# Seven of the second image's 24 state products on GpSimd in place of three

## The chip, the cores and the metric

The kernel runs on one Trainium2 chip, as the same program on all 8 cores. Each core works on two of the 16 images, and no core waits for another. The metric is the device time in microseconds of the slowest core. A core has five engines that run their own instruction queues in order and meet at semaphores: TensorE (PE in the profile, with its weight loads as PEld), VectorE (DVE), ScalarE (ACT), GpSimd (POOL) and SyncE (SP), which here issues the DMAs.

## The reference

The input is 16 images of 96 channels and 32 x 32 pixels in float32. Four blocks follow one another, each on a group-normalised x, each added to x: a small network per channel that gives a likelihood, a long convolution through a Fourier transform, a selective state-space scan, and an involution of 5 x 5 taps. The change lies in the third block, and it shares its engines with the fourth. Cut to these two:

```python
# third block: d in 192 inner channels, n in 16 states, t in 1024 pixels of an image
delta = softplus(dt_lin + b_dt)
A = -exp(A_log)
def step(h, inp):
    u_t, d_t, B_t, C_t = inp
    dA = exp(d_t[..., None] * A)
    h = dA * h + (d_t * u_t)[..., None] * B_t[:, None, :]
    y_t = einsum('bdn,bn->bd', h, C_t)
    return (h, y_t)
_, ys = lax.scan(step, h0, (u_seq, d_seq, B_seq, C_seq))
y = (ys.transpose(1, 2, 0) + D[None, :, None] * x_conv) * silu(z_gate)
x = x + einsum('bdl,cd->bcl', y, W_out)
# fourth block: 25 taps, 8 heads, filters computed from each pixel
f = einsum('bcij,cf->bijf', gn(x), filt_w).reshape(b, h, w, 5, 5, 8)
out = einsum('bhgklij,bijklh->bhgij', patches, f)
x = x + out
```

## The kernel before

The first two blocks take up to about 205 us and are not touched. `stage_c` then holds the third and fourth blocks for both images.

**The scan.** 192 inner channels times 16 states are 3072 rows of 1024 pixels. They are cut into 24 tiles of 128 rows (8 channels by 16 states), numbered q = 0 to 23. For each tile:

- TensorE spreads delta over the states into one of two PSUM tiles, `delta_rows` 0 and 1, in turn (L1696, "the spread" below), and ScalarE turns it into the decay in place (L1840).
- A DMA loads delta times u into a tile of SBUF, out of a ring of nine (`tile()`, L1436). GpSimd multiplies it with B in four quarters of 128x256 (`inflow`, L1346).
- VectorE runs the scan over the tile (`scan_tile`, L2024).
- The state is multiplied with C (`times_c`, L1368), "the product" below. Where this is VectorE's, the scan writes its state to the PSUM tile, VectorE makes one 128x1024 product right behind the scan, and TensorE may spread tile q+2 only once the product has read the PSUM tile. Where it is GpSimd's, the scan writes over the SBUF tile, GpSimd makes the product in four quarters, and the PSUM tile is free when the scan ends. `POOL_HC` lists which q of each image these are.
- After every three tiles TensorE sums the states into `ysum` (L1581), four steps behind. That also frees three tiles of the ring.

**The turns.** A turn is a loop over q = 0 to 23, written out for every engine, and its code order is the order of the queue. The first turn scans image 0. The second scans image 1 and does the fourth block of image 0 beside it. The last has no scan: it ends image 1. In a step q GpSimd does, in this order, `inflow` of tile q, the product of tile q-2 if it is in `POOL_HC`, and its tap products.

**The taps.** A tap product (`tap_product`, L1304) multiplies shifted pixels with filters. For image 0 there are 25. Taps 1, 3, 5 to 19 and 20 to 24, 15 in all, are GpSimd's, each in four parts of 128x192. The ten others are VectorE's, each one 128x768 instruction with both inputs in SBUF. The table `TAPS_AT` places taps 0 to 19 in the steps 13 to 23 of the second turn, and 20 to 24 behind it. TensorE adds each tap into PSUM (L1677), one step later, in its own queue. The first tap waits for the filters (L2129 on VectorE, the last of four in step 12).

**The end of the scan.** TensorE's queue has there, in this order: taps 15 and 16, the `ysum` of tiles 18 to 20, the spread of tile 23, taps 17 and 18, taps 19 and 20, and the `ysum` of tiles 21 to 23. Behind that last one come VectorE's gating (L2029), the output projection (L1603), a group norm and the 25 taps of image 1, which GpSimd has no part in.

Of the kernel before, what the change touches and what calls it, by code (L numbers as in the profile page):

```python
# [1052 lines left out]

POOL_HC = [(1, 4, 7, 10, 13, 16, 19), (4, 9, 19)]


TAP_ORDER = [(di, dj) for dj in (2, 1, 3, 0, 4) for di in range(K5)]
# [70 lines left out]
def stage_c(nc, env, I, D, out):  # L1130

    with ExitStack() as ctx:
# [103 lines left out]
        def wait(eng, signal, turn, n):  # L1236

            value = signal.at(turn, n)
            if value > 0:
                eng.wait_ge(signal.sem, value)  # L1240
# [19 lines left out]
        def shared(eng, signal, pools, img, q):  # L1260

            mine = q in pools[img]
            eng.wait_ge(signal[mine].sem, sum((n in pools[e]) == mine for e in range(img + 1) for n in range(q + 1 if e == img else NSCAN)))
# [72 lines left out]
        def tile(img, q):  # L1336

            return hs[(img * NSCAN + q) % RING]

        def inflow(eng, engine, b, par, q):  # L1340

            turn, slot = divmod(b * NSCAN + q, RING)
            wait(eng, s_bc, b, s_bc.per)
            eng.wait_ge(s_du[slot], 16 * (turn + 1))
            for part in quarters():
                last = engine.tensor_tensor(tile(b, q)[:, part], tile(b, q)[:, part], bst[par][:, part], ALU.mult)  # L1346
            last.then_inc(s_dbu.sem, 1)
# [5 lines left out]
        def state(img, q):  # L1353

            return tile(img, q) if q in POOL_HC[img] else pd[q % 2]

        def wait_rows_free(eng, img, q):

            if q in POOL_HC[img]:
                wait(eng, s_h, img, q + 1)  # L1360
            else:
                shared(eng, s_hc, POOL_HC, img, q)

        def times_c(eng, engine, img, par, q, k):

            wait(eng, s_h, img, q + 1)
            for part in quarters() if k else (slice(0, L),):
                last = engine.tensor_tensor(tile(img, q)[:, part], state(img, q)[:, part], cst[par][:, part], ALU.mult)  # L1368
            last.then_inc(s_hc[k].sem, 1)
# [126 lines left out]
        def _(t):  # L1496
# [76 lines left out]
            def ysum(b, r):  # L1573

                for i in range(3):
                    shared(t, s_hc, POOL_HC, b, 3 * r + i)
                for h in range(2):
# [323 lines left out]
        def _(p):  # L1901
# [8 lines left out]
            def turn(b, use, front=False, scan=False, tail=False):  # L1910
                par = b % 2
                for q in range(NSCAN):
                    if scan:
                        inflow(p, nc.gpsimd, b, par, q)
                        if q - 2 in POOL_HC[b]:
                            times_c(p, nc.gpsimd, b, par, q - 2, 1)
# [10 lines left out]
        def _(v):  # L1927
# [86 lines left out]
            def turn(b, use, front=False, scan=False, tail=False):  # L2014
# [69 lines left out]
                for q in range(NSCAN):  # L2084
# [12 lines left out]
                    if q < HLAG and tail:  # L2097
                        times_c(v, nc.vector, d, 1 - par, NSCAN + q - HLAG, 0)
                    if q >= HLAG and scan and q - HLAG not in POOL_HC[b]:
                        times_c(v, nc.vector, b, par, q - HLAG, 0)  # L2100
# [261 lines left out]
```

## Time and profile before

| what | value |
|---|---|
| median of 3 runs | 494.32 us (494.06 to 495.14) |
| the profiled execution | 495.07 us |
| span of its slowest core (core 6) | 493.3 us |
| spans of the 8 cores | 489.6 to 493.3 us |
| busy: PE, DVE, ACT, POOL | 370.8, 378.6, 214.6, 204.7 us |
| second turn, first scan to last scan | 323.3 to 436.4 us |

The span is the time from a core's first instruction to its last. The run's time is 1.8 us longer than the span of its slowest core. Busy times are sums over the whole span, and they hide that the engines take turns in being the fullest. A view of one engine in order of time gives for each row its start, its length, the line, and in square brackets the idle time before it and who ended it. A row can merge several instructions ("x4").

### The profile page before, as it was taken

To read this page: it belongs to the slowest core of one execution; us is meant where nothing else is said; L and a number is where in the kernel's file an instruction comes from. 1 tells how busy PE (TensorE), PEld (TensorE's weight loads), DVE (VectorE), ACT (ScalarE), POOL (GpSimd) and SP (SyncE) were. 2 spreads that over 40 slices of the span, in tenths; PEclk is the share of its full clock that TensorE was granted. 3 is DMA by queue.
4 is the path that set the end of the run, shared out by engine and by line. 5 is a ranking of instruction groups with operands and counts; after the bars stand their busy time and mean duration, and the time that the engine had idled before them with its cause. 6 is when DMAs were issued, how large, how long until landed. Compare 5 with 4: busy or idle time off the path is not lost.

```text
span 493.3 us, 4431 instructions; the slowest of 8 cores (489.6 to 493.3 us)
## 1 busy us (share of the span) xinstructions
PE 370.8 (75%) x1354; PEld 160.9 (33%) x1354; DVE 378.6 (77%) x460; ACT 214.6 (44%) x281; POOL 204.7 (42%) x320
## 2 busy tenths in 40 slices
PE   1417999978795987686498853779547998688886
PEld 1107543223231522232133211223124553235543
DVE  3766677778887403959997989879998999844994
ACT  3253688956510526247925883265932222011000
POOL 0461000100100000069589897184766999990000
PEclk9855799979978598595879976557767799799999
DMA  3770051400000001796279582592585962000600
GB/s 84 159 166 6 0 123 38 116 2 0 0 0 0 3 0 27 169 225 155 65 180 237 143 191 53 124 252 73 123 209 141 244 156 52 1 0 23 200 0 32
DMA packets 17344, 46.53 MB, mean 94 GB/s; under 512 B 5115, under 2 KB 6841, under 8 KB 17197
## 3 DMA queue, kind: packets, MB, share of 16 engines
q1 hardware_dynamic: 17321, 46.26, 39.1%
q8 instruction: 11, 0.18, 0.2%
q14 instruction: 12, 0.10, 0.1%
HBM read 30.45 MB, written 2.62 MB: 67 GB/s over the span
## 4 chain that ended last, share of the span: by engine, by line
PE 27%; DVE 24%; issue 6%; ACT 4%; DMA 2%; POOL 2%; SPq 1%; DVEq 0%; ACTq 0%; POOLq 0%
DVE delta_rows L2024 9%; PE spare L1677 6%; PE ysum L1581 4%; PE spare L1531 3%; PE spare L1592 3%; DVE late L1304 3%; PE ysum L1677 3%; DVE late L1368 3%; PE delta_rows L1696 2%; DMA late<-du_scratch 2%; DVE late L2024 1%; ACT delta_rows L1840 1%; DVE early L2049 1%; PE delta_rows L153 1%; DVE early L2055 1%
## 5 line engine op out<-in xcount | busy, mean ns | idle before, releaser
L1346 POOL TENSOR_TENSOR late<-late,early 128x256 f32<-128x256 f32 x192 | 124.5, 682 | 67.5 <-DMA late<-du_scratch 67.5
L1840 ACT ACTIVATE delta_rows<-delta_rows,w_nega 128x1024 f32<-128x1024 f32 x48 | 52.2, 1087 | 111.3 <-PE delta_rows L1696 111.2
L2024 DVE TENSOR_TENSOR_SCAN delta_rows<-delta_rows,late 128x1024 f32<-128x1024 f32 x38 | 86.9, 2288 | 15.5 <-ACT delta_rows L1840 9.3
L1696 PE MATMUL delta_rows<-dstk,w_sel 96*128 96x512 f32 x96 | 45.7, 562 | 40.7 <-DVE late L1368 31.7
L1368 DVE TENSOR_TENSOR late<-delta_rows,early 128x1024 f32<-128x1024 f32 x38 | 46.5, 1224 | 1.2
L1696 PEld LDWEIGHTS delta_rows<-dstk,w_sel 96*128 96x128 f32 x96 | 18.6, 229 | 74.7 <-DVE late L1368 41.1
L1368 POOL TENSOR_TENSOR late<-late,early 128x256 f32<-128x256 f32 x40 | 31.6, 820 | 26.8 <-DVE late L2024 26.8
L1581 PE MATMUL ysum<-late,w_ysel 128*32 128x512 f32 x192 | 42.6, 799 | 0.0
L1677 PE MATMUL spare<-late,w_eye 128*128 128x384 f32 x100 | 37.1, 517 | 4.5 <-POOL late L1304 4.3
L1304 DVE TENSOR_TENSOR late<-late 128x768 f32<-128x768 f32 x35 | 33.2, 990 | 0.0
L769 POOL TENSOR_TENSOR late<-late 96x1 f32<-96x1 f32 x4 | 2.2, 554 | 74.4 <-DVE late L641 74.4
L1304 POOL TENSOR_TENSOR late<-late 128x192 f32<-128x192 f32 x60 | 29.3, 519 | 3.9 <-DVE late L2129 3.9
L589 DVE SCALAR_TENSOR_TENSOR early<-early,late,h 96x512 f32<-96x512 f32 x24 | 17.7, 738 | 16.3 <-ACT early L816 16.2
L902 PE MATMUL h<-early,late 128*96 128x512 f32 x48 | 28.8, 685 | 0.6 <-DVE late L578 0.6
L1677 PE MATMUL ysum<-late,w_eye 128*128 128x384 f32 x76 | 26.0, 493 | 4.0 <-DVE late L2082 4.0
L909 PE MATMUL h<-early,late 96*96 96x512 f32 x48 | 26.7, 638 | 2.6 <-DVE early L589 2.6
L1677 PEld LDWEIGHTS spare<-late,w_eye 128*128 128x128 f32 x100 | 19.7, 201 | 18.0 <-POOL late L1304 5.2
L816 ACT ACTIVATE early<-h,late 96x512 f32<-96x512 f32 x24 | 16.3, 678 | 15.5 <-PE h L902 15.3
L2024 DVE TENSOR_TENSOR_SCAN late<-delta_rows,late 128x1024 f32<-128x1024 f32 x10 | 22.8, 2277 | 0.0
L597 DVE SCALAR_TENSOR_TENSOR late<-t,late,h 96x512 f32<-96x512 f32 x24 | 17.7, 739 | 2.6 <-ACT t L823 2.4
L514 POOL TENSOR_TENSOR late<-late 96x512 f32<-96x512 f32 x2 | 2.5, 1272 | 40.6 <-ACT late L837 40.6
L823 ACT ACTIVATE t<-h,late 96x512 f32<-96x512 f32 x24 | 16.3, 678 | 6.9 <-PE h L909 6.6
(266 smaller groups left out, 637.6 us busy)
## 6 DMA issues: line engine op xcount, KB each, us to landing
late<-du_scratch SPq DMA_DIRECT2D x48, 512.0 KB, 8.7
dstk<-early SPq DMA_DIRECT2D x16, 192.0 KB, 3.9
early<-late SPq DMA_DIRECT2D x21, 128.0 KB, 2.3
late<-late SPq DMA_DIRECT2D x4, 567.0 KB
early<-bc_scratch SPq DMA_DIRECT2D x4, 512.0 KB, 6.7
late<-late SPq DMA_DIRECT2D x4, 504.0 KB, 5.1
du_scratch<-early SPq DMA_DIRECT2D x4, 384.0 KB, 3.4
late<-late SPq DMA_DIRECT2D x2, 697.5 KB, 7.0
```

Of the source, the lines that this page charges most:

```text
L589: nc.vector.scalar_tensor_tensor(out=u2[k % 2][:], in0=t2[k % 2][:], scalar=env["tanh_f"][:, 3 + s:4 + s], in1=h2[k % 2][0:C], op0=ALU.mul ...
L597: nc.vector.scalar_tensor_tensor(out=u3[k % 6][:], in0=t3[k % 2][:], scalar=env["tanh_f"][:, 6 + s:7 + s], in1=h3[k % 2][:], op0=ALU.mult, ...
L902: nc.tensor.matmul(h2[k % 2][0:C], env["w2"][:, s, :], tin[par][side][:, s, half(h)], start=True, stop=True).then_inc(s_h2.sem, 1)
L909: nc.tensor.matmul(h3[k % 2][:], env["w3"][:, s, :], u2[k % 2][:], start=True, stop=True).then_inc(s_h3.sem, 1)
L1304: last = engine.tensor_tensor(tapped[(d * TAPS + n) % NP][:].rearrange("p (s h g) -> p s h g", s=SB, h=HEADS)[:, s:s + rows], xs[:, dj, di ...
L1346: last = engine.tensor_tensor(tile(b, q)[:, part], tile(b, q)[:, part], bst[par][:, part], ALU.mult)
L1368: last = engine.tensor_tensor(tile(img, q)[:, part], state(img, q)[:, part], cst[par][:, part], ALU.mult)
L1581: mm = nc.tensor.matmul(py[p, half(h)], env["ysel"][:, g % 4, :], tile(b, 3 * r + i)[:, half(h)], start=False, stop=(g % 4 == 3))
L1677: mm = nc.tensor.matmul(inv_sum(d, k), env["eye128"][:], tapped[(d * TAPS + n) % NP][:, k * SB * C // 2:(k + 1) * SB * C // 2], start=Fals ...
L1696: mm = nc.tensor.matmul(pd[q % 2][:, half(h)], sel, dstk[j][:, half(h)], start=True, stop=True)
L1840: nc.scalar.activation(pd[q % 2][:], pd[q % 2][:], ACT.Exp, scale=env["nega"][:, c * NG + g:c * NG + g + 1]).then_inc(s_da.sem, 1)
L2024: nc.vector.tensor_tensor_scan(state(img, q)[:], pd[q % 2][:], tile(img, q)[:], 0.0, ALU.mult, ALU.add).then_inc(s_h.sem, 1)
```

## The change

One line changes. `POOL_HC[1]`, the list for the second image, was (4, 9, 19) and becomes the list of the first image. So the products of tiles 1, 7, 10, 13 and 16 go from VectorE to GpSimd, and that of tile 9 goes from GpSimd to VectorE. The scans of these tiles write to SBUF or to PSUM accordingly, and what TensorE's spreads and `ysum` wait for follows.

```diff
-POOL_HC = [(1, 4, 7, 10, 13, 16, 19), (4, 9, 19)]
+POOL_HC = [(1, 4, 7, 10, 13, 16, 19), (1, 4, 7, 10, 13, 16, 19)]
```

GpSimd's queue in the second turn before, from tap 1 (step 13) to tap 11 (step 19). L1304 is a tap, L1346 the inflow of a tile:

```order
L1304 TENSOR_TENSOR late<-late 128x192 x4
L1346 TENSOR_TENSOR late<-late,early 128x256 x4
L1304 TENSOR_TENSOR late<-late 128x192 x4
L1346 TENSOR_TENSOR late<-late,early 128x256 x4
L1304 TENSOR_TENSOR late<-late 128x192 x4
L1346 TENSOR_TENSOR late<-late,early 128x256 x4
L1304 TENSOR_TENSOR late<-late 128x192 x4
L1346 TENSOR_TENSOR late<-late,early 128x256 x4
L1304 TENSOR_TENSOR late<-late 128x192 x4
L1346 TENSOR_TENSOR late<-late,early 128x256 x8
L1304 TENSOR_TENSOR late<-late 128x192 x4
```

The same queue now, from tap 1 to the product of tile 16 (step 18). L1368 is a product:

```order
L1304 TENSOR_TENSOR late<-late 128x192 x4
L1346 TENSOR_TENSOR late<-late,early 128x256 x4
L1304 TENSOR_TENSOR late<-late 128x192 x4
L1346 TENSOR_TENSOR late<-late,early 128x256 x4
L1368 TENSOR_TENSOR late<-late,early 128x256 x4
L1304 TENSOR_TENSOR late<-late 128x192 x4
L1346 TENSOR_TENSOR late<-late,early 128x256 x4
L1304 TENSOR_TENSOR late<-late 128x192 x4
L1346 TENSOR_TENSOR late<-late,early 128x256 x4
L1304 TENSOR_TENSOR late<-late 128x192 x4
L1346 TENSOR_TENSOR late<-late,early 128x256 x4
L1368 TENSOR_TENSOR late<-late,early 128x256 x4
```

Two groups of four products stand between the first tap and tap 11, ahead of all later inflows and taps. The products of tiles 1, 7 and 10 stand ahead of the first tap, and that of tile 9 has left it.

VectorE's queue from the scan of tile 8 to the scan of tile 10 (the listing calls a scan SCALAR_TENSOR_TENSOR, the trace TENSOR_TENSOR_SCAN), with - for before and + for now:

```order
 L2024 SCALAR_TENSOR_TENSOR delta_rows0<-delta_rows0,late 128x1024
 L1368 TENSOR_TENSOR late<-delta_rows0,early 128x1024
-L2024 SCALAR_TENSOR_TENSOR late<-delta_rows1,late 128x1024
+L2024 SCALAR_TENSOR_TENSOR delta_rows1<-delta_rows1,late 128x1024
+L1368 TENSOR_TENSOR late<-delta_rows1,early 128x1024
 L2129 TENSOR_TENSOR late<-spare,w_inside 128x400
-L2024 SCALAR_TENSOR_TENSOR delta_rows0<-delta_rows0,late 128x1024
-L1368 TENSOR_TENSOR late<-delta_rows0,early 128x1024
+L2024 SCALAR_TENSOR_TENSOR late<-delta_rows0,late 128x1024
```

Tile 9 gets its product on VectorE and tile 10 loses it. The products of tiles 1, 7, 13 and 16 go in the same way as that of tile 10.

## Rows read from the trace of the kernel before

**Rows 1.** The page: busy time, share of the span and instructions of each engine.

```profile
PE 370.8 (75%) x1354; PEld 160.9 (33%) x1354; DVE 378.6 (77%) x460; ACT 214.6 (44%) x281; POOL 204.7 (42%) x320
```

**Rows 2.** The page: busy tenths in 40 slices of 12.3 us each.

```profile
DVE  3766677778887403959997989879998999844994
POOL 0461000100100000069589897184766999990000
```

**Rows 3.** Stretches: us, busy by engine, granted clock, DMA share, GB/s.

```profile
core 6: us, PE busy (x) PEld busy (x) DVE busy (x) ACT busy (x) POOL busy (x), PEclk, DMA share, GB/s
425.00:430.30 5.30, 5.24 (x8) 2.53 (x8) 3.57 (x3) 0.00 (x0) 5.30 (x10) 0.52 0.01 3
430.30:438.00 7.70, 7.70 (x34) 3.75 (x33) 4.89 (x4) 2.37 (x2) 7.70 (x16) 1.00 0.00 0
381.94:443.69 61.75, 55.03 (x191) 27.13 (x191) 52.83 (x36) 13.25 (x12) 61.75 (x104) 0.89 0.38 92
```

**Rows 4.** The chain of waits: start, us, what.

```profile
416.41 1.23 POOL late L1304
...
420.58 2.54 POOL late L1368 x3
...
423.56 1.46 POOL late L1304 x3
...
432.89 5.16 PE spare L1677 x16
438.06 1.88 PE ysum L1581 x12
...
439.96 1.23 DVE early L2029
```

**Rows 5.** GpSimd in order of time, 330 to 438 us.

```profile
347.34 4.31 POOL L1368 TENSOR_TENSOR late<-late,early 128x256 f32<-128x256 f32 x4 [8.40 <-DVE late L2024]
...
370.83 2.43 POOL L1368 TENSOR_TENSOR late<-late,early 128x256 f32<-128x256 f32 x4 [4.05 <-DVE late L2024]
373.22 4.81 POOL L1346 TENSOR_TENSOR late<-late,early 128x256 f32<-128x256 f32 x8
...
381.94 1.93 POOL L1304 TENSOR_TENSOR late<-late 128x192 f32<-128x192 f32 x4 [3.90 <-DVE late L2129]
...
385.61 1.35 POOL L1346 TENSOR_TENSOR late<-late,early 128x256 f32<-128x256 f32 x1
...
419.99 3.14 POOL L1368 TENSOR_TENSOR late<-late,early 128x256 f32<-128x256 f32 x4
423.09 1.92 POOL L1304 TENSOR_TENSOR late<-late 128x192 f32<-128x192 f32 x4
...
432.34 11.35 POOL L1304 TENSOR_TENSOR late<-late 128x192 f32<-128x192 f32 x24
```

**Rows 6.** VectorE in order of time.

```profile
312.00 2.29 DVE L2024 TENSOR_TENSOR_SCAN delta_rows<-delta_rows,late 128x1024 f32<-128x1024 f32 x1
314.32 1.23 DVE L1368 TENSOR_TENSOR late<-delta_rows,early 128x1024 f32<-128x1024 f32 x1
315.46 2.29 DVE L2024 TENSOR_TENSOR_SCAN delta_rows<-delta_rows,late 128x1024 f32<-128x1024 f32 x1
...
385.24 1.23 DVE L1304 TENSOR_TENSOR late<-late 128x768 f32<-128x768 f32 x1
...
428.14 2.30 DVE L2024 TENSOR_TENSOR_SCAN delta_rows<-delta_rows,late 128x1024 f32<-128x1024 f32 x1 [1.73 <-POOL late L1346]
```

**Rows 7.** TensorE in order of time.

```profile
331.87 6.65 PE L1603 MATMUL spare<-early,w_wout 96*96 96x512 f32 x8
...
425.06 5.32 PE L1677 MATMUL spare<-late,w_eye 128*128 128x384 f32 x8 [3.55 <-POOL late L1304]
...
441.33 3.65 PE L1603 MATMUL delta_rows<-early,w_wout 96*96 96x512 f32 x8 [1.42 <-DVE early L2029]
```

## The prediction

> **What bounds the kernel now.** I read four views. The page's busy times come first: no engine is full over the whole span, and GpSimd, at 42%, looks like the one with most room [rows 1]. The 40 slices correct that. GpSimd is nearly idle in slices 4 to 17, while in slices 32 to 36 it stands at 9 tenths throughout, beside VectorE's 9, 9, 8, 8 and 4 [rows 2]. So what a product costs there is not set by the share of 42%. The stretches show it exactly: from 381.94 to 443.69 us GpSimd is busy for 61.75 of 61.75 us, TensorE for 55.03, VectorE for 52.83 [rows 3]. That stretch begins with tap 1, for which GpSimd had waited 3.90 us on the filters from VectorE, and ends with tap 24 [rows 5]. The third view is the chain of waits. From 416 us it goes through GpSimd's tap (416.41), product (420.58) and tap (423.56), then through TensorE's additions of taps at 425.06 and 432.89 and the last `ysum` at 438.06, to the gating at 439.96, from which the end of image 1 hangs [rows 4, 7]. Last, one engine at a time: TensorE waits 3.55 us for GpSimd's tap 15 [rows 7], and VectorE waits 1.73 us for an inflow at 428.14 [rows 6]. GpSimd therefore holds the end of the second turn, and has not a microsecond free in the 43 us ahead of it. VectorE holds the part before tap 1.
>
> **The change part by part.** All goes by the profiled execution: span 493.3 us, its time 495.07 us. That is 0.75 us above the median of 494.32, so a difference found on the trace is added to the median.
>
> *VectorE, ahead of tap 1.* A product is 1.23 us long, and from its start to the next scan's 315.46 - 314.32 = 1.14 us pass [rows 6], which is what one is worth in a full queue. Tiles 1 and 7 lose theirs: 2 x 1.14 = 2.3 us. Tile 9 gains one and tile 10 loses one; these cancel. The last filters of step 12 come behind the scan of tile 11, so tap 1 could start 2.3 us earlier, at 379.6 in place of 381.94. What lies beside this on GpSimd: the products of 1, 7 and 10 are added and that of 9 goes, net 2 x 2.39 = 4.8 us (370.83 to 373.22, [rows 5]). It idled 8.40 us ahead of the product of tile 4 and 4.05 + 3.90 us around that of tile 9 [rows 5], so these are hidden. If that cover were gone, as when the product of tile 10 waits for its scan and holds up inflow 13, tap 1 would keep its old time and the gain be 0. The other end is all three removed products counted and tile 9's hidden behind TensorE: 3.4 us. I take 2.3.
>
> *GpSimd, between tap 1 and tap 20.* Products of tiles 13 and 16 are added, and nothing is removed, since that of 19 stays. Behind each, in the same queue, stand all later inflows (for which scans wait) and taps (for which TensorE waits). A product took 2.39 us with nothing against it, 3.14 at 419.99, and 4.31 at 347.34 [rows 5]. The difference has a source. At 385.24 VectorE ran a tap of 1.23 us, and GpSimd's quarter of an inflow that started at 385.61 took 1.35 us, where the eight at 373.22 took 4.81 / 8 = 0.60 each [rows 5, 6]. So each VectorE tap costs GpSimd some 0.75 us, whatever GpSimd is doing then. There are ten such taps before and after, so a new product brings 2.39 us and no blocking of its own. Two: +4.8 us. Were each charged what the one at 419.99 took, it would be +6.3, and at the longest row +8.6; these are the other bounds.
>
> The Trainium skill (SBUF — State Buffer, "Who interferes with whom") says that a VectorE instruction with two SBUF inputs and a GpSimd instruction that reads SBUF exclude each other, the second blocking until the first is done. By that rule the blockings are counted by VectorE's taps, whose number stays, and this term stays at two bare products; it would be the dearer 2 x 3.14 only if every product met a tap that would else have met nothing. The 1.35 us of [rows 5] fits the rule.
>
> *VectorE in that stretch* loses two more products, 2.3 us. It was waiting for GpSimd already at 428.14 [rows 6], so this becomes idle time and is worth nothing. *TensorE's spreads* of tiles 3, 9, 12, 15 and 18 may start a product earlier, that of tile 11 later: it hides in the same wait, since a scan needs the inflow too.
>
> *The end.* The last six taps run 11.35 / 6 = 1.89 us each from 432.34 [rows 5], so tap 20 is ready at 436.1. TensorE adds four taps in 5.16 us before the last `ysum` at 438.06 [rows 4], 1.3 each, so it begins tap 20's at 436.7: 0.6 us of slack. The delay of GpSimd reaches `ysum` less 0 to 0.6 us. It is 0 if TensorE, having waited for tap 15, runs through in the same 13 us as now (425.06 to 438.06). I take 0.2. Tap 23 is done 3 x 1.89 behind tap 20, at 441.8, and its addition stands behind the projection, which ends at 444.98 [rows 7]; both move by about the same, so the 3 us between them stay. What follows 441 us has no GpSimd work and is the same.
>
> *Sum:* -2.3 + 4.8 - 0.2 = +2.3 us. Median 494.32 + 2.3 = **496.6 us**. From the bounds, best -3.4 + 4.8 - 0.6 = +0.8 (495.1), worst 0 + 8.6 = +8.6 (502.9). The rows nearest to each term leave -2.3 + 4.8 - 0.6 = +1.9 to -2.3 + 6.3 = +4.0; with 0.5 us on both sides for the scatter of the runs, 495.7 to 498.8 is the forecast's own range.
>
> **The rivals.**
>
> *Faster: VectorE is what holds the second turn.* VectorE has 77% of the span and nine tenths in most slices of the scans [rows 1, 2]. If GpSimd's products were absorbed, the four products saved would come off whole: 4 x 1.14 = 4.6 us, 489.8 us. The place is steps 13 to 22 of the second turn. It decides if GpSimd has 4.8 us free between tap 1 and tap 20; for it speaks only that VectorE is idle just 1.73 us there at one row. Against it: 61.75 of 61.75 us, and TensorE's wait of 3.55 us [rows 3, 7]. A weaker form, in which part of the blocking of GpSimd also goes because VectorE idles more, would end near 493.
>
> *No difference.* The shift ahead of tap 1 and the two products cancel if each product in the stretch takes the place of blocked time, some 2 x 1.2 us. Since ten VectorE taps meet a GpSimd that is never idle, I see no blocked time to fill. 494.3 us.
>
> *Slower by TensorE's clock.* After its idle time of 3.55 us TensorE is granted 0.52 of 2.4 GHz, its lower level of 1.2 GHz, for the 5.3 us that follow, and all of it behind that [rows 3, 7]. Two taps then take 5.32 us, as long as four at full clock. With GpSimd slower, TensorE has more gaps: it did 55.03 us of work in 61.75, and now waits for more. If the fall comes once more, in the projection behind the last `ysum`, the eight matmuls take 6.65 in place of 3.65 us, as they did at 331.87 [rows 7]: +3.0, 499.6 us. If it holds from tap 17 through the projection the four taps take 2 x 5.32 in place of 5.16, and it is 5.5 + 3.0 more, 505.1. Against it: the wait for tap 15 is as long as now, and from there on GpSimd has the same order of work as now, so TensorE's gaps there stay under 1 us by my count.
>
> **How the numbers follow.** Forecast 0.62; TensorE's clock 0.14; no difference 0.11; faster 0.13. A measurement of this kernel tells some 0.2%, 1 us, from no change: faster is under 493.3, slower above 495.3. The forecast lies above that but for its lowest part, 0.02, and the clock rival wholly; so slower 0.74, same 0.13, faster 0.13. For 8 in 10 the range leaves out the faster rival and the far end of the clock: 494.0 to 500.5 us, which holds the forecast, no difference, and the clock rival's first price.
>
> **What would show it.** Right: in the changed kernel's GpSimd view tap 1 starts near 379.6 us, the stretch from there to tap 24 has no idle time and lasts about 66.5 us in place of 61.75; tap 15 ends near 427.5, tap 20 near 438.6; the last `ysum` starts near 440.4; from the gating to the end the spans agree within 0.5 us. VectorE waits for inflows (L1346) by several us more than 1.7 there, from about tile 17 on. A product of tile 13 or 16 takes 2.4 to 3.2 us. Wrong: GpSimd has idle time between tap 1 and tap 24, or the quarters next to a VectorE tap no longer take 1.3 us, or tap 1 stays at 381.9, or the granted clock from 430 us on falls below 1.0.

## The result, and the profile after

The change makes the kernel slower: 501.02 us (median of 4 runs, 500.65 to 501.36) beside 494.32 us for the kernel before, or +6.7 us. The ratio is 1.0132, with a 95% interval of 1.0112 to 1.0151. Medians and ratios here and below are of fast runs: some runs fell in a slower state of the chip, among them a fourth one of the kernel before at 512.73 us, and are left out. The forecast was +2.3 us and 496.6 us, with a range up to 500.5. The sign was right, and the size was about a third of what came.

The page of the changed kernel (core 2, the slowest) answers to [rows 1, 2]:

```profile
span 498.8 us, 4443 instructions; the slowest of 8 cores (493.8 to 498.8 us)
...
PE 370.5 (74%) x1354; PEld 161.9 (32%) x1354; DVE 377.5 (76%) x456; ACT 214.8 (43%) x281; POOL 215.1 (43%) x336
...
DVE  3775676879876405779988989699998987734994
POOL 0470000000100000087888787293987999990000
```

GpSimd has 16 instructions and 10.4 us more. VectorE has 4 products fewer (4 x 1.23 = 4.9 us), yet its busy time falls by only 1.1 us. Something on VectorE has become longer, and that row is the first clue.

A span is a poor ruler here. The first scan of the second turn starts at 319.5 to 323.8 us on the eight cores before and at 317.1 to 322.6 after, though nothing ahead of it differs. So I read three intervals on each core and take the mean of the eight:

| interval, mean of 8 cores | before | change | difference |
|---|---|---|---|
| first scan of the second turn to tap 1 | 58.49 | 59.31 | +0.8 |
| tap 1 to the last `ysum` | 55.97 | 61.82 | +5.9 |
| last `ysum` to the end of the span | 55.15 | 55.20 | +0.1 |

The three make +6.7 us, as the medians do. The loss lies in the two intervals that the forecast spoke of, and the end is the same, as it said. Each of the two is worse than forecast.

VectorE of the changed kernel, from the first scan of the second turn (columns: start, us, then the instruction and in brackets the idle time before it):

```profile
322.56 2.30 DVE L2024 TENSOR_TENSOR_SCAN delta_rows<-delta_rows,late 128x1024 f32<-128x1024 f32 x1 [4.33 <-POOL late L1346]
...
333.24 2.29 DVE L2024 TENSOR_TENSOR_SCAN delta_rows<-delta_rows,late 128x1024 f32<-128x1024 f32 x1
335.44 6.39 DVE L2049 SCALAR_TENSOR_TENSOR early<-early 96x1024 f32<-96x1024 f32 x1
341.76 1.21 DVE L1368 TENSOR_TENSOR late<-delta_rows,early 128x1024 f32<-128x1024 f32 x1
```

L2049 is the rounding of the softplus, with both inputs in SBUF. It counts as 6.39 us of busy time. Before, it took 2.72 us at the same place, and where GpSimd is idle it takes about 1.2 (experiment 7). The scan just ahead of it, which has one input in PSUM, took 2.29 us as elsewhere, though GpSimd was as busy. What GpSimd does meanwhile:

```profile
324.00 7.20 POOL L1346 TENSOR_TENSOR late<-late,early 128x256 f32<-128x256 f32 x12 [1.47 <-DMA late<-du_scratch]
331.17 2.42 POOL L1368 TENSOR_TENSOR late<-late,early 128x256 f32<-128x256 f32 x4
333.56 7.19 POOL L1346 TENSOR_TENSOR late<-late,early 128x256 f32<-128x256 f32 x12
...
381.95 1.93 POOL L1304 TENSOR_TENSOR late<-late 128x192 f32<-128x192 f32 x4 [1.67 <-DVE late L2129]
...
391.94 2.43 POOL L1368 TENSOR_TENSOR late<-late,early 128x256 f32<-128x256 f32 x4
...
410.01 2.42 POOL L1368 TENSOR_TENSOR late<-late,early 128x256 f32<-128x256 f32 x4
...
427.93 2.64 POOL L1304 TENSOR_TENSOR late<-late 128x192 f32<-128x192 f32 x4
...
437.18 11.36 POOL L1304 TENSOR_TENSOR late<-late 128x192 f32<-128x192 f32 x24
```

Inflows 1 to 6 form one run without a gap from 324.00 to 333.56 + 7.19 = 340.75 us, and the product of tile 1 (331.17) now stands in the middle of it. L2049 ends at 341.83, which is 340.75 + 1.08. Before, the run was 14.36 us long in place of 16.75, and ended at 338.94:

```profile
324.58 14.36 POOL L1346 TENSOR_TENSOR late<-late,early 128x256 f32<-128x256 f32 x24 [1.28 <-DMA late<-du_scratch]
```

L2049 ended at 340.02 there, again 1.08 us behind it. So VectorE seems to wait for the end of GpSimd's whole run, and the product of tile 1 makes that run longer. The experiments test this.

The second interval is GpSimd's, as forecast. These stretches answer to [rows 3] (us, busy time by engine, granted clock, DMA share, GB/s):

```profile
381.95:448.54 66.59, 54.52 (x190) 27.25 (x189) 50.53 (x33) 13.26 (x12) 66.59 (x112) 0.90 0.34 85
430.62:436.04 5.42, 5.42 (x9) 2.52 (x9) 3.02 (x2) 0.00 (x0) 5.42 (x11) 0.50 0.01 3
436.04:443.73 7.69, 7.69 (x32) 3.74 (x31) 4.02 (x3) 2.37 (x2) 7.69 (x16) 0.99 0.00 0
```

GpSimd is busy for 66.59 of 66.59 us, 4.84 more than before. TensorE's clock follows the same course as before, half for the 5.4 us behind its wait and full from there. The chain of waits (start, us, what), which answers to [rows 4]:

```profile
382.43 1.46 POOL late L1304 x3
...
422.47 0.06 POOL late L1346
...
426.13 1.83 POOL late L1368 x3
...
428.40 2.18 POOL late L1304 x3
...
430.62 5.49 PE spare L1677 x8
436.11 1.87 PE ysum L1581 x12
...
438.63 5.16 PE spare L1677 x16
443.80 1.88 PE ysum L1581 x12
...
445.70 1.23 DVE early L2029
```

Its end is that of before. But GpSimd is in it all the way from tap 1 to tap 15, where before it entered only at 416.41, behind TensorE, ScalarE and VectorE's scans.

### The profile page after: what moved, and what is told of

It is laid out like the page before. It is cut to its first block, busy times and chain, and to the rows that moved or that the text cites. A ratio compares the mean times of both kernels' runs of the same rounds, so it can differ in the third digit from the quotient of the medians.

```text
span 498.8 us, 4443 instructions; the slowest of 8 cores (493.8 to 498.8 us)
## 1 busy us (share of the span) xinstructions
PE 370.5 (74%) x1354; PEld 161.9 (32%) x1354; DVE 377.5 (76%) x456; ACT 214.8 (43%) x281; POOL 215.1 (43%) x336
## 4 chain that ended last, share of the span: by engine, by line
PE 20%; POOL 16%; DVE 15%; issue 9%; ACT 4%; DMA 3%; SPq 1%; DVEq 0%; POOLq 0%; ACTq 0%
POOL late L1346 11%; DVE delta_rows L2024 4%; PE spare L1531 3%; PE spare L1592 3%; POOL late L1368 3%; PE spare L1677 3%; POOL late L1304 3%; PE ysum L1677 2%; DVE late L1304 2%; PE ysum L1581 2%; DMA late<-du_scratch 2%; DVE late L1368 1%; PE delta_rows L1696 1%; ACT delta_rows L1840 1%; PE delta_rows L153 1%
## 5 line engine op out<-in xcount | busy, mean ns | idle before, releaser
L1346 POOL TENSOR_TENSOR late<-late,early 128x256 f32<-128x256 f32 x192 | 124.1, 680 | 64.6 <-DMA late<-du_scratch 64.6
L2024 DVE TENSOR_TENSOR_SCAN delta_rows<-delta_rows,late 128x1024 f32<-128x1024 f32 x34 | 77.9, 2290 | 22.2 <-POOL late L1346 11.6
L1696 PE MATMUL delta_rows<-dstk,w_sel 96*128 96x512 f32 x96 | 46.7, 574 | 37.4 <-DVE late L1368 25.4
L1368 POOL TENSOR_TENSOR late<-late,early 128x256 f32<-128x256 f32 x56 | 41.1, 763 | 27.2 <-DVE late L2024 27.2
L1581 PE MATMUL ysum<-late,w_ysel 128*32 128x512 f32 x192 | 41.5, 781 | 1.4 <-issue 1.4
L1368 DVE TENSOR_TENSOR late<-delta_rows,early 128x1024 f32<-128x1024 f32 x34 | 41.6, 1223 | 1.1
L1304 DVE TENSOR_TENSOR late<-late 128x768 f32<-128x768 f32 x35 | 33.2, 990 | 0.0
L2024 DVE TENSOR_TENSOR_SCAN late<-delta_rows,late 128x1024 f32<-128x1024 f32 x14 | 31.9, 2279 | 1.5 <-POOL late L1346 1.5
L1304 POOL TENSOR_TENSOR late<-late 128x192 f32<-128x192 f32 x60 | 30.8, 546 | 1.7 <-DVE late L2129 1.7
```

Source lines behind the costliest of these rows:

```text
L1304: last = engine.tensor_tensor(tapped[(d * TAPS + n) % NP][:].rearrange("p (s h g) -> p s h g", s=SB, h=HEADS)[:, s:s + rows], xs[:, dj, di ...
L1581: mm = nc.tensor.matmul(py[p, half(h)], env["ysel"][:, g % 4, :], tile(b, 3 * r + i)[:, half(h)], start=False, stop=(g % 4 == 3))
L1696: mm = nc.tensor.matmul(pd[q % 2][:, half(h)], sel, dstk[j][:, half(h)], start=True, stop=True)
L2024: nc.vector.tensor_tensor_scan(state(img, q)[:], pd[q % 2][:], tile(img, q)[:], 0.0, ALU.mult, ALU.add).then_inc(s_h.sem, 1)
```

## The experiments

Eleven kernels ran, besides the two. They ran in three groups, each beside the kernel before, whose median was 494.95 us in the first (experiments 1 to 4), 495.08 in the second (6 to 8 and 10) and 494.80 in the third (5, 9 and 11). "Tap 1" below means its distance from the first scan of the second turn, and "stretch" means from tap 1 to the last `ysum`, both as a mean of the eight cores of the profiled execution. The distance scatters: two kernels with the same work ahead of tap 1, the one before and that of experiment 2, have 58.49 and 58.12, so differences under 0.4 us there say nothing. No experiment leaves out work.

**1. The product of tile 1 alone.** The list is (1, 4, 9, 19).

```diff
-POOL_HC = [(1, 4, 7, 10, 13, 16, 19), (4, 9, 19)]
+POOL_HC = [(1, 4, 7, 10, 13, 16, 19), (1, 4, 9, 19)]
```

> POOL_HC[1] = (1, 4, 9, 19): before with only the product of tile 1 moved to GpSimd. Theory (blocked rounding): GpSimd's run of work from inflow 1 on becomes one product, 2.4 us, longer without a gap, VectorE's L2049 of that turn waits for the end of the run and takes about 6.4 us in place of 2.7, tap 1 starts about 61 us after the turn's first scan in place of 58.5, and the time is +2.4 us, about 497. Rival 1 (TensorE's chain of pixels and filters sets tap 1, so that VectorE's gains and losses ahead of it are hidden): tap 1 stays at 58.5 and the time is that of before. Rival 2 (the forecast's step: each product off VectorE ahead of tap 1 is worth 1.14 us): tap 1 at 57.4, the time -1.1 us.

Measured: 496.30 us, ratio 1.0019 (0.9989 to 1.0049). The time alone decides nothing. The profile does: L2049 took 6.31 us in the mean, in place of 2.68, tap 1 moved from 58.49 to 59.90, and the stretch stayed at 55.77. On its slowest core:

```profile
331.75 2.43 POOL L1368 TENSOR_TENSOR late<-late,early 128x256 f32<-128x256 f32 x4
334.13 7.20 POOL L1346 TENSOR_TENSOR late<-late,early 128x256 f32<-128x256 f32 x12
...
336.02 6.40 DVE L2049 SCALAR_TENSOR_TENSOR early<-early 96x1024 f32<-96x1024 f32 x1
```

Taking a product off VectorE makes VectorE later. The scan of tile 4 comes 2.3 us later, and at the scan of tile 10 it is still 2.3. At the scan of tile 11, which waits for filters that come from TensorE, it is 1.4, and that is what reaches tap 1. So 2.4 was right at its source, and my +2.4 for the time was too large because 0.9 us hides in TensorE's chain here. The forecast's step (-1.1) is refuted.

**2. The products of tiles 13 and 16 alone.** The list is (4, 9, 13, 16, 19).

> POOL_HC[1] = (4, 9, 13, 16, 19): before with only the products of tiles 13 and 16 added on GpSimd, those that stand among the taps. Theory: tap 1 stays at 58.5 us after the first scan, from tap 1 to the last ysum 61.8 us in place of 55.9 (two bare products of 2.4, a VectorE tap's blocking of 0.7 that now falls ahead of tap 15, and 0.2 of slow clock behind it), time +5.8 us, about 500.3. Rival (the forecast's sum for this part, GpSimd's queue less TensorE's slack): +4.6 us, about 499.1. Rival (part of it hides, the rest of the loss is elsewhere): under +3.

Measured: 501.25 us, ratio 1.0104 (1.0033 to 1.0176); tap 1 at 58.12, the stretch 61.81. The theory's numbers hold, and the whole +5.8 of the stretch belongs to these two products. The median is 6.3 us above that of the kernel before, but the interval of the ratio runs from 1.6 to 8.7 us. By the intervals of the profile the two cost 5.5 us alone, where the whole change costs 6.7.

**3. The change without its product of tile 1.** The list is (4, 7, 10, 13, 16, 19).

> POOL_HC[1] = (4, 7, 10, 13, 16, 19): the change without its product of tile 1. Theory (blocked rounding): L2049 goes back from 6.4 to 2.7 us, tap 1 starts 57.1 us after the first scan (58.5 less the product of tile 7), tap 1 to the last ysum stays at 61.8, time about 498.9, some 2 us under the change. Rival (TensorE's chain sets tap 1): tap 1 where the change has it, 59.3, the time about 501. Rival (each product off VectorE is worth 1.14 us): the time about 502, for one product fewer is taken off.

Measured: 498.33 us, ratio 1.0056 (1.0030 to 1.0082); L2049 2.68 us, tap 1 at 56.36, the stretch 61.57. The rounding is back at its old length, and tap 1 comes 2.95 us earlier than in the change. The rival, by which TensorE sets tap 1, falls. Tap 1 is also 0.7 us earlier than the 57.1 that I expected: the gain of tile 7 is larger than its row (experiment 9).

**4. A gap in GpSimd's run.** The change, with GpSimd made to wait ahead of inflow 5.

```diff
                 for q in range(NSCAN):
+                    if b == 1 and q == 5 and scan:
+                        wait(p, s_da, b, 5)
                     if scan:
                         inflow(p, nc.gpsimd, b, par, q)
```

> The change with a gap put into GpSimd's run: in the second image's turn GpSimd waits ahead of inflow 5 for the decay of tile 4 (about 338.8 us on the change's clock). Nothing is left out. Theory (VectorE's instruction with two SBUF inputs waits for the end of GpSimd's unbroken run): L2049 starts when inflow 4 is done and takes about 1.6 us in place of 6.4, and L2055 behind it then meets the run of inflows 5 and 6 and is held in its place, so that the time gains only 1 to 2 us, about 499.5. Rival (L2049 is long for another reason, such as ScalarE's logarithm or the du transfer): L2049 stays near 6.4 us and the time at 501 or above.

Measured: 497.37 us, ratio 1.0022 (0.9995 to 1.0048), 3.6 us under the change (4.7 by the intervals), for an idle time of 2.8 us put into GpSimd's queue. L2049 took 1.63 us in place of 6.39, tap 1 came at 54.81 in place of 59.31, and the stretch stayed at 61.61. On the slowest core (lines moved by two, L2051 is the rounding, and L2057 is the old L2055, the step of the softplus that uses its result):

```profile
334.15 2.42 POOL L1346 TENSOR_TENSOR late<-late,early 128x256 f32<-128x256 f32 x4
339.36 5.80 POOL L1346 TENSOR_TENSOR late<-late,early 128x256 f32<-128x256 f32 x8 [2.78 <-ACT delta_rows L1840]
...
335.96 1.70 DVE L2051 SCALAR_TENSOR_TENSOR early<-early 96x1024 f32<-96x1024 f32 x1
...
341.46 1.40 DVE L2057 SCALAR_TENSOR_TENSOR early<-early 96x1024 f32<-96x1024 f32 x1
```

The rounding starts its work when inflow 4 is done. This shows that it is GpSimd's unbroken work which holds it. But my theory also said that L2057 would then be held by the run of inflows 5 and 6, and it was not. It took 1.40 us, and the run took 5.80 us in place of 4.81, so here GpSimd gave way after one instruction. That part of the expectation was wrong, and the gain was larger than the 1 to 2 us I gave.

**5. The gap one inflow later.** The same wait, ahead of inflow 6.

```diff
+                    if b == 1 and q == 6 and scan:
+                        wait(p, s_da, b, 6)
```

> The change with the gap in GpSimd's run put ahead of inflow 6 (waiting for the decay of tile 5) in place of inflow 5. Nothing is left out. Theory (the rounding is held to the end of the unbroken run): it takes one inflow longer than with the first gap, 4.0 us in place of 1.6 and of 6.4 without a gap. Rival (it gets in at some boundary between two inflows anyway, and the first gap helped in another way): 1.6 or 6.4.

Measured: 498.46 us, ratio 1.0073 (1.0047 to 1.0099). On seven of the eight cores the rounding took 3.95 to 4.07 us, as expected. With the gap behind inflow 4, 5 or 6 it takes 1.63, 4.0 and 6.39 us, steps of 2.4, one inflow each. On core 0 it took 1.21 us:

```profile
332.32 5.80 POOL L1346 TENSOR_TENSOR late<-late,early 128x256 f32<-128x256 f32 x8
...
334.02 1.21 DVE L2051 SCALAR_TENSOR_TENSOR early<-early 96x1024 f32<-96x1024 f32 x1
```

There GpSimd gave way, and its run is again 1 us longer for it. The same instruction, in the same program at the same place, was held on seven cores and let in on one.

**6. The rounding later, on the change.** L2049 goes behind the product, the additions of the output projection and the statistics of step 4.

```diff
-                    if scan and q == 4:
+                    if scan and q == 4 and b != 1:
                         rounding(lc, b, 1)
...
                     if scan:
+                        if q == 4 and b == 1:
+                            rounding(lc, b, 1)
                         if q == 4:
                             log1p(lc)
```

> The change with VectorE's rounding (L2049 in the change's lines) of the second image's turn moved within step 4: behind the product, the two additions of the output projection and the statistics, right ahead of L2055. Nothing is left out. Theory (blocked rounding): those four pieces of 3.9 us now run while GpSimd's run lasts, the rounding starts some 1.5 us before the run ends and takes about 2.5 us, L2055 starts about 19.3 us after the turn's first scan in place of 22.9, tap 1 at about 56 in place of 59.3, tap 1 to the last ysum unchanged at 61.8; the time about 497.6, 3.4 us under the change. Rival (TensorE's chain sets tap 1): tap 1 moves by under 1 us and the time stays at 500 or above.

Measured: 497.99 us, ratio 1.0058 (1.0042 to 1.0075), 3.0 us under the change. L2055 starts 18.95 us after the turn's first scan, tap 1 is at 55.73, and the stretch is 61.75: all three as expected.

**7. The rounding later, on the kernel before.**

> The kernel before with the same move of the rounding, and POOL_HC[1] = (4, 9, 19) as it was. Theory: GpSimd's run ends 15.6 us after the first scan, ahead of the rounding's new place at 17.8; it takes 1.1 us in place of 2.7, L2055 starts at 18.9 in place of 20.4, tap 1 at 57.0 in place of 58.5, tap 1 to the last ysum 55.9; time -1.5 us, about 493.3. Rival (what is won ahead of tap 1 hides behind TensorE's chain): no difference.

Measured: 494.24 us, ratio 0.9977 (0.9953 to 1.0001), which is no proof of a gain. In the profile L2049 took 1.17 us in place of 2.68, its price when GpSimd is idle, and tap 1 came at 56.68 in place of 58.49. The kernel before already paid 1.5 us for this wait, in a row that the profile counts as busy.

**8. Three products, none among the taps.** The list is (4, 7, 10).

> POOL_HC[1] = (4, 7, 10): three products on GpSimd as before, all of them ahead of tap 1, none among the taps. Theory (GpSimd's queue sets tap 1 to the last ysum; ahead of tap 1 GpSimd has room): tap 1 at 56.4 us after the first scan, as in the run without tile 1; from tap 1 to the last ysum 55.9 less the product of tile 19 and what VectorE then holds, about 53.8; time -4.3 us, about 490.5. Rival (VectorE or TensorE becomes the bound as soon as GpSimd has a product less): the stretch stays within 0.5 of 55.9 and the time at 492.5 or above.

Measured: 490.72 us, ratio 0.9909 (0.9875 to 0.9943); tap 1 at 56.44, the stretch 53.38. GpSimd's work in the stretch is one product less than before, and 2.6 us go. With no, one and three GpSimd products among the taps the stretch is 53.38, 55.97 and 61.8 us: 2.6 for the first and 2.9 for each of the two others. VectorE now fills the stretch too, 51.81 of 53.36 us (core 3, the slowest; columns as above):

```profile
380.05:433.41 53.36, 48.65 (x174) 24.79 (x172) 51.81 (x35) 13.25 (x12) 53.36 (x88) 0.94 0.45 106
```

**9. Tile 9 in place of tile 10.** The list is (4, 7, 9).

> POOL_HC[1] = (4, 7, 9): tells what the product of tile 7 alone brings ahead of tap 1 against before, and with (4, 7, 10) what tile 10 in place of 9 brings. If each counts as the forecast had it (tile 7 1.14, tile 10 for 9 nothing), tap 1 is at 57.4 us after the first scan and (4, 7, 10) had its 56.4 by chance of the cores. If product 10 brings a microsecond that product 9 does not, since VectorE's queue is what the filters wait for and TensorE's spread of tile 11 hides tile 9's, tap 1 is at 57.4 and that of (4, 7, 10) stays 1 us under it on all cores. Stretch behind it 53.4 either way; time about 491.6.

Measured: 490.47 us, ratio 0.9916 (0.9883 to 0.9949); tap 1 at 56.59, the stretch 53.38. Against (4, 7, 10) neither interval differs by more than 0.15 us, so tile 10 for tile 9 is worth nothing, as the forecast had it. But tap 1 is not at 57.4: tile 7 alone brings 1.9 us. At the scans of tiles 8 and 10 it is 1.26 us, near the 1.14 of [rows 6], and at the scan of tile 11 1.89. The additional 0.6 us come in TensorE's part between them, and I can't say from what. Up to 0.4 of them can be scatter: experiment 2 has that scan 0.36 us ahead of the kernel before with the same work ahead of it.

**10. Four products ahead of the taps, and the rounding later.** The list is (1, 4, 7, 10).

> POOL_HC[1] = (1, 4, 7, 10) with the rounding moved as in the other two. Theory: tap 1 at about 55.5 us after the first scan, the stretch behind it 53.8, time about 489.7. Rival (the product of tile 1 costs more in GpSimd's run than it brings, wherever the rounding stands): slower than the run with (4, 7, 10).

Measured: 489.88 us, ratio 0.9892 (0.9856 to 0.9928); tap 1 at 55.61, the stretch 53.55.

**11. The same without tile 1.** The list is (4, 7, 10), and the rounding is later.

> POOL_HC[1] = (4, 7, 10) with the rounding moved behind the statistics of step 4. Theory: L2055 starts at 19.2 us after the first scan, as in the kernel before with the same move, tap 1 at 56.4 less some 1.2, 55.2, the stretch from tap 1 to the last ysum 53.4; time about 489.6, the same as with (1, 4, 7, 10) within the scatter, for there the product of tile 1 lengthens GpSimd's run by what it spares VectorE. Rival (the product of tile 1 is worth its 1.14 us on VectorE once the rounding stands elsewhere): 1 us slower than that run.

Measured: 489.72 us, ratio 0.9885 (0.9851 to 0.9918); L2049 1.17 us, tap 1 at 55.98, the stretch 53.50. Tap 1 is 0.8 us later than I expected. In time this and the one above are the same within their scatter, 5.1 us under the kernel before and 11.3 under the change. In the profile tile 1 brings at most 0.4 us at tap 1, no more than the scatter, where VectorE's row says 1.14. The rounding takes 2.28 us with it, being held for the rest of GpSimd's longer run, and 1.17 without it, which takes back about what the product spares.

## Why the prediction was wrong

**What bounds the kernel: right.** From tap 1 GpSimd has no idle time, its two added products come off nowhere, and VectorE's wait for inflows grows: 11.6 us over the span in place of 6.2, in these rows of the waits of before and of the change (engine and line, what it waited for: us, times, longest):

```profile
DVE delta_rows L2024 <- POOL late L1346: 6.2, 3, 4.3
```

```profile
DVE delta_rows L2024 <- POOL late L1346: 11.6, 6, 4.3
```

The faster rival and that of no difference fall with it, and TensorE's clock did nothing new, so that rival falls too. One reading was off without bearing on this: in slices 32 to 36 VectorE stands at 9, 9, 9, 8 and 4 [rows 2], and not at 9, 9, 8, 8 and 4.

**VectorE ahead of tap 1: wrong, and the main miss.** The term was -2.3 us, and +0.8 was measured. In the trace tap 1 starts at 381.95 us, where the prediction named 379.6 for right and 381.9 for wrong. I counted tiles 1 and 7 as 1.14 us each, and named as cover for GpSimd's added product of tile 1 its idle time of 8.40 us ahead of the product of tile 4 [rows 5]. That idle time does hide it on GpSimd. What I did not ask is whether VectorE would wait for a pause of GpSimd's, rather than for its results. The product of tile 1 moves the end of GpSimd's run by 2.4 us, and L2049 with it: +2.4 at the scan of tile 4 in place of -1.1 (experiments 1 and 3), taken away by a gap (4, 5) or by moving the rounding (6). At tap 1 the product of tile 1 costs 1.4 us by itself (experiment 1) and 2.95 within the change (experiment 3), in place of a gain of 1.14. The other moves bring 2.1 us (58.49 to 56.36) in place of 1.14, and 2.95 - 2.1 is the +0.8. So the step missed by 4.1 us at tile 1, and it was luck that 1.0 us came back elsewhere. Why that part was larger than its row is open; up to 0.4 us of it can be scatter.

The row was there to be read. I had used the blocking only one way, VectorE's taps against GpSimd's quarters. The other way stood in VectorE's order of time before, in a row I did not quote:

```profile
337.30 2.72 DVE L2049 SCALAR_TENSOR_TENSOR early<-early 96x1024 f32<-96x1024 f32 x1
```

The same line took 1.69 us at 294.66, and GpSimd's run ended at 338.94 us.

**Tile 10 for tile 9: right,** at nothing (experiment 9).

**GpSimd between tap 1 and tap 20: right for the queue.** From the start of tap 1 to the start of tap 19 it was 50.40 us [rows 5] and is 437.18 - 381.95 = 55.23, +4.83 for the +4.8 forecast, and the products took 2.42 and 2.43 us.

**The end: mis-sized, by 1.2 us.** The forecast took off 0.2 us of slack at tap 20. TensorE never used that slack. It waits for tap 15 and runs through from there: 438.06 - 425.06 = 13.0 us before [rows 4], 443.80 - 430.62 = 13.2 after. So tap 15 decides, and it comes 5.55 us later and not 4.8: its end is 430.57 - 381.95 = 48.62 us behind tap 1, where it was 425.01 - 381.94 = 43.07 [rows 5]. It is 43.1 us on all eight cores before, and 48.6 on all eight in the change and in experiment 2. With GpSimd slower, one more of VectorE's taps (the even ones up to 18) starts ahead of the end of tap 15, the tenth of ten. Before and in the change it is this row:

```profile
425.42 1.00 DVE L1304 TENSOR_TENSOR late<-late 128x768 f32<-128x768 f32 x1
```

```profile
429.08 1.11 DVE L1304 TENSOR_TENSOR late<-late 128x768 f32<-128x768 f32 x1
```

Tap 15 itself took 2.64 us in place of 1.92. I had written that the number of blockings stays, which is true of the whole stretch and not of its part up to tap 15. 5.55 + 0.2 of TensorE is 5.8, and experiment 2 gives the same 5.8 for the two products alone. With the first term, +0.8, it makes the +6.7 of the result; the forecast had -2.3 + 4.6.

The Trainium skill (SBUF — State Buffer, "Who interferes with whom") says that a VectorE instruction with two SBUF inputs and a GpSimd one that reads SBUF exclude each other, the second waiting until the first is done. I had applied it as one instruction against one. The 6.39, 4.00 and 1.63 us of the runs agree with the exclusion, but the wait was for up to nine GpSimd instructions in a row, so by one instruction the rule would have given about 0.6 + 1.1 = 1.7 us, my estimate, and here the measurement decides.

## What to carry to other kernels

Before work goes to GpSimd, look at VectorE's rows beside it as well as at GpSimd's idle time: an instruction of VectorE with two SBUF inputs that is longer than its twin elsewhere may be waiting, although the profile calls it busy, and a longer run of GpSimd can make it wait longer. A fuller share over the span says little: GpSimd at 42% was the bound of the second turn, and taking one product off it there, and giving it tiles 7 and 10 in place of 9 where it idled, gave -4.4 us where the change had put two more there and lost 6.7. Where spans of cores scatter by some 5 us for reasons ahead of the change, intervals between two events of the same core show far less, here under 0.4 us in the mean.

## What the runs showed of the hardware that I had not expected

- A VectorE instruction of 1.1 us with both inputs in SBUF (96x1024, float32) was held for 5.3 us by nine GpSimd instructions of 0.6 us that followed one another without a gap. It ended 1.08 us behind the last of them, on all eight cores in the change.
- GpSimd does not always hold on. In the turn of the first image the same line at 294.66 us was let in after one GpSimd instruction (1.69 us), VectorE's taps were all let in, between 0.95 and 1.4 us, and in experiment 5 the rounding was let in on one core and held on seven. Each time, GpSimd lost 0.7 to 1 us by it. What decides between the two is open.
- An idle time of 2.8 us put into GpSimd's queue made the kernel 3.6 us faster (experiment 4), though GpSimd holds the end of that turn. It stood where GpSimd idles anyway: in the change it waits 8.40 us for VectorE behind that run.
